# A two-layer token mixer with experts: the second convolution as one run of strips, shared values, a re-split gate loop and re-tiled experts

## What was changed

In the second convolution the loop over images goes: all 64 strips are one sequence, loop passes no longer drain (the first eight blocks stand ahead of the loop, and each pass begins at block 8 of its own and ends with the first eight of the next). Masks at the image edges come from a table of eight passes. The window's keys are split into 112 and 84 instead of 98 and 98, so that the values of eight columns of keys serve two neighbouring blocks; one matmul of values a block is issued instead of two, into a ring of four.

```diff
-            with pe.Fori(0, B, 1) as b:
-                for g in range(2):
-                    for j in range(6):
-                        strip(b * NPROD + g, j, g)
-                with pe.Fori(0, LOOPS1, 1) as it:
-                    n = b * LOOPS1 + it
-                    for i in range(NB1 + 8):
+            for g in range(2):
+                for j in range(6):
+                    strip(g, j, g)
...
+            for i in range(HEAD):
+                turn_of(0, i)
+            with pe.Fori(0, LOOPS_ALL, 1) as n:
+                for i in range(HEAD, NB1 + HEAD):
+                    turn_of(n, i)
...
-                            for k in range(2):
-                                last = pe.matmul(value_ps[0:KHALF, C * k:C * k + C],
-                                                 xwin[v % SLOTS][:, BS * vc + WIN // 2 * k:BS * vc + WIN // 2 * (k + 1), :].rearrange("c k r -> c (k r)"),
-                                                 wv_sb[:], start=True, stop=True, skip_group_check=True)
+                    for k, col in enumerate((0, 1) if vc == 0 else (vc + 1,)):
+                        cols = min(BS, PADW - BS * col)
+                        last = pe.matmul(value_ps[0:cols * WIN, C * k:C * k + C],
+                                         xwin[v % SLOTS][:, BS * col:BS * col + cols, :].rearrange("c k r -> c (k r)"),
+                                         wv_sb[:], start=True, stop=True, skip_group_check=True)
...
                 if j < 2:
                     for r in range(ROWS):
-                        last = pe.transpose(strip_ps[:, W * r:W * r + W], xhat[:, ROWS * j + r, :], ident[:])
+                        last = pe.transpose(strip_ps[:, r:ROWS * W:ROWS], xhat[:, ROWS * j + r, :], ident[:])
```

```diff
-                    for r in range(GROWS):
+                    for r in range(GROWS // 2):
                         last = dve.tensor_scalar(xhat[:, r, :], xg[u][:, r, :], moments[:, r, 0:1], rstd[:, r:r + 1],
                                                  ALU.subtract, ALU.mult)
...
+                    act.wait_ge(shifted, s + 1)
+                    for r in range(GROWS // 2, GROWS):
+                        last = act.activation(xhat[:, r, :], xg[u][:, r, :], ACT.Identity, bias=shift[:, r:r + 1], scale=rstd[:, r:r + 1])
...
-                    pe.wait_ge(xT_ready, s)
-                    pe.wait_ge(logit_ready, s)
+                    pe.wait_ge(xT_ready, s + 1)
+                    pe.wait_ge(logit_ready, s + 1)
```

```diff
-                    sp.wait_ge(out_kept, g + 1)
+                    sp.wait_ge(pre_ready, g * 2)
+                    sp.wait_ge(out_summed, g * 2)
                     sp.dma_start(w1_sb[u][:], w1_g[bass.ds(g, 1), 0:C, :, :].rearrange("g d e h -> d (g e) h")).then_inc(w_loaded[u], 16)
-                    for e in range(EG):
-                        sp.dma_start(w2_sb[u][:, e], w2_g[bass.ds(g, 1), e, 0:HID, :].rearrange("g (k h) o -> h (g k) o", h=128)
+                    sp.dma_start(w2_sb[u][:].rearrange("h e k o -> h e (k o)"),
+                                 w2_g[bass.ds(g, 1), :, 0:HID, :].rearrange("g e (h k) o -> h (g e) (k o)", k=HC)).then_inc(w_loaded[u], 16)
...
-                    for e in range(EG):
-                        for k in range(HC):
-                            at = (e * HC + k) * B
-                            last = pe.matmul(hid_ps[:, at:at + B], w1_sb[u][:, e, 128 * k:128 * k + 128],
-                                             pooledT[:, bass.ds(g * EG + e, 1), :].rearrange("p e b -> p (e b)"),
-                                             start=True, stop=True, skip_group_check=True)
+                    for i in range(2):
+                        for j in range(4):
+                            last = pe.matmul(hid_ps[i][32 * j:32 * j + 32, :],
+                                             pooledT[:, g * EG + 4 * i + j, :],
+                                             w1_sb[u][:, 4 * i + j, :], start=True, stop=True, tile_position=(0, 32 * j),
+                                             skip_group_check=True)
+                        last.then_inc(hid_summed, 1)
+                    for i in range(2):
+                        pe.wait_ge(hid_ready, g * 2 + i + 1)
+                        pe.wait_ge(hidT_ready, g * 2)
                         for k in range(HC):
+                            last = pe.transpose(turn_ps[i][:, 128 * k:128 * k + 128], hid[i][:, k::HC], ident[:])
+                        last.then_inc(hid_turned, 1)
+                    for i in range(2):
+                        pe.wait_ge(hidT_ready, g * 2 + i + 1)
+                        pe.wait_ge(out_kept, g * 2)
+                        for k in range(HC):
+                            for j in range(4):
+                                last = pe.matmul(out_ps[i][32 * j:32 * j + 32, 0:C], hidT[i][:, k, 32 * j:32 * j + 32],
+                                                 w2_sb[u][:, 4 * i + j, k, :], start=(k == 0), stop=(k == HC - 1),
+                                                 tile_position=(0, 32 * j), skip_group_check=True)
+                        last.then_inc(out_summed, 1)
...
+            sp.wait_ge(out_kept, 2 * (E // EG))
+            for j in range(4):
+                sp.dma_start(out_hbm[:, j].rearrange("s b c -> b s c"), out_b[32 * j:32 * j + B]).then_inc(out_moved, 16)
+            sp.wait_ge(out_moved, 64)
+            sp.dma_start(out_e[:], out_hbm.rearrange("s j b c -> (s j) b c")).then_inc(out_moved, 16)
```

More of the change, by code:

```diff
@@ L628, in ffn_phase @@
         half = sb("half", [128, B * TOP])
-        xg = [sb(f"xg{i}", [128, GROWS, C]) for i in range(2)]
+        xg_all = sb("xg", [128, 2, GROWS, C])
+        xg = [xg_all[:, i] for i in range(2)]
         stats = sb("stats", [128, GROWS, 6])
@@ L1102 @@
 NB1 = BODY * NBC
+LOOPS_ALL = B * LOOPS1
+HEAD = 8
 SPAN = 2 * WIN - 1
@@ L1152, in conv1_phase @@
         probT = [sb(f"probT{i}", [128, PAIRS, 2, 128]) for i in range(2)]
-        value = [sb(f"value{i}", [128, 2, C]) for i in range(2)]
+        value = sb("value", [128, 4, C])
         attT = [sb(f"attT{i}", [128, 2, 2, BS * BS]) for i in range(2)]
@@ L1242, in _, with load, load_residual @@
                 load_bias(h2)
-            with sp.Fori(0, B, 1) as b:
-                def store(it, u):
-                    sp.wait_ge(z_added, (b * LOOPS1 + it) * (NB1 // 2) + (u + 1) * (NBC // 2))
+            def load(t, back=0):
+                sp.wait_ge(xhat_ready, t)
+                sp.dma_start(xs[:], x1_rows[:, bass.ds((t - back) * BS + first_row, BS), :]).then_inc(xs_loaded, 16)
+            def load_residual(t, u, before):
+                sp.wait_ge(x2_stored[u % 2], before)
+                for h in range(2):
+                    for r, src in enumerate(block_rows(x1, t * BS + first_row, h)):
+                        p = h * BS * BS + r * BS
+                        sp.dma_start(xres[u % 2][p:p + BS], src).then_inc(xres_loaded[u % 2], 16)
@@ L1247, in store, with pass_of @@
+            for t in range(3):
+                load(t)
+            load_residual(0, 0, 0)
+            def pass_of(n, is_last):
+                for u in range(BODY):
+                    t = n * BODY + u
+                    load(t + 3, 1 if is_last and u == BODY - 1 else 0)
+                    load_residual(t + 1, u + 1, n * (BODY // 2 * 256) + (u + 1) // 2 * 256)
+                    sp.wait_ge(z_added, n * (NB1 // 2) + (u + 1) * (NBC // 2))
                     for h in range(2):
-                        for r, dst in enumerate(block_rows(x2, b * H + it * (BODY * BS) + u * BS, h)):
+                        for r, dst in enumerate(block_rows(x2, t * BS, h)):
@@ L1271, in _ @@
+            with sp.Fori(0, LOOPS_ALL - 1, 1) as n:
+                pass_of(n, False)
+            pass_of(LOOPS_ALL - 1, True)
+            sp.wait_ge(xs_loaded, (B * STRIPS_B + 3) * 16)
+            sp.wait_ge(xres_loaded[0], (B * STRIPS_B // 2 + 1) * 256)
             for u in range(2):
@@ L1317, in queries @@
                                    bcast(bcast(pair_scale[:], 2, 2), 3, BS * BS), ALU.mult).then_inc(q_ready, 1)
-            with pool.Fori(0, B, 1) as b:
-                for g in range(2):
-                    done = b * NPROD + g
+            for g in range(2):
+                strip_scale(g)
+                pool.wait_ge(strip_kept, g * 6 + 2)
+                edges(xwin, g, 0 if g else None)
+                pool.wait_ge(strip_kept, g * 6 + 4)
+                edges(kwin, g, 0 if g else None).then_inc(edges_ready, 1)
+                if g == 1:
+                    for k in range(QPIECES):
+                        queries(0, k)
@@ new lines, in turn_of @@
+            def turn_of(n, i):
+                m = lag(i, 2)
+                if m is not None:
+                    pool.wait_ge(inv_ready, n * NB1 + m + 1)
+                    pool.tensor_tensor(prob[m % 4][:], prob[m % 4][:], bcast(inv[m % 4][:], 2, NKEY), ALU.mult
+                                       ).then_inc(prob_ready, 1)
```

(166 more changed lines are left out.)

390 lines of the change are left out of this document (96 added, 294 removed).

## What the kernel has to compute

```
x = x + conv0(layernorm(x))      # outlook attention, 3 x 3 (not touched)
x = x + experts0(layernorm(x))
x = x + conv1(layernorm(x))      # 8 x 8 query blocks, 14 x 14 windows of keys, 8 heads of 16,
                                 # softmax(q k + position bias) v, projection
x = x + experts1(layernorm(x))
# experts: each of 64 experts takes its 8 best tokens of an image (softmax over all 16384 tokens),
# pools them with their probabilities, then 128 -> 512 -> gelu -> 128,
# and adds the result, weighted, to those 8 tokens
```

## The kernel as it stood

| what | value |
|---|---|
| time, median of 3 runs | 9226.78 us (9221.49 to 9232.55) |
| the profiled execution, its own time | 9221.83 us |
| its span | 9220.1 us |
| mean granted TensorE clock | 0.854 |
| busy: PE, DVE, ACT, POOL | 81%, 69%, 53%, 31% |
| second convolution | about 4320 us to 8330 us, 1024 blocks |
| last expert phase | about 8330 us to the end |
| in it: gate loop; expert groups | 8349 to 8784 us; 8894 to 9121 us |
| median issue to landing of 2,048 KB of expert weights | 8.0 us |

### Profiler output for the unedited kernel

The page is one execution under the profiler, slowest core; times in us unless marked ns, Lnnn a source line. Parts: engine busy times, 40 slices in busy tenths (PEclk is TensorE's granted clock), DMA queues, the critical chain, the costliest instruction groups (busy, mean ns, idle before and its releaser), DMA issues. The chain is left out here.

```text
span 9220.1 us, 369245 instructions
## 1 busy us (share of the span) xinstructions
PE 7440.9 (81%) x141914; PEld 5663.8 (61%) x141914; DVE 6360.1 (69%) x22166; ACT 4884.0 (53%) x15035; POOL 2844.0 (31%) x2469
## 2 busy tenths in 40 slices
PE   6888888888888866393998979897989899895658
PEld 5667776776677742292666656665666566662248
DVE  8888887888878879802666656665666566668941
ACT  3444444444444433200887868786878688783300
POOL 0000000000000012202665656564656556562211
PEclk9999999999999975555999989998999899995555
DMA  3333333333333332330111111011111111112232
GB/s 79 92 93 89 93 92 92 91 92 91 93 91 87 94 85 80 84 109 17 27 25 34 25 32 30 23 31 26 30 30 30 29 27 25 34 25 69 82 99 65
DMA packets 1115597, 563.39 MB, mean 61 GB/s; under 512 B 455664, under 2 KB 1077812, under 8 KB 1113840
## 3 DMA queue, kind: packets, MB, share of 16 engines
q1 hardware_dynamic: 1109744, 535.27, 22.8%
q0 software_dynamic: 4096, 4.17, 0.2%
HBM read 375.83 MB, written 162.33 MB: 58 GB/s over the span
## 5 line engine op out<-in xcount | busy, mean ns | idle before, releaser
L1342 POOL TENSOR_TENSOR c_prob<-c_prob,c_inv 128x784 f32<-128x784 f32 x1024 | 1530.3, 1494 | 1487.0 <-DVE c_inv L1457 1487.0
L1539 ACT ACTIVATE c_prob<-c_score,c_low 128x196 f32<-128x196 f32 x4096 | 1815.4, 454 | 88.0 <-DVE c_low L1397 88.0
L528 PE MATMUL c_v_ps<-c_wv,c_xT 128*32 128x128 f32 x39168 | 1432.5, 283 | 163.4 <-issue 162.9
L440 ACT ACTIVATE c_V<-c_v_ps 128x512 f32<-128x512 f32 x1224 | 734.6, 600 | 1563.2 <-PE c_v_ps L528 1561.3
L528 PEld LDWEIGHTS c_v_ps<-c_wv,c_xT 128*32 128x32 f32 x39168 | 1170.0, 114 | 415.3 <-issue 290.3
L225 DVE TENSOR_TENSOR c_band<-c_A,c_mask 128x2016 f32<-128x2016 f32 x612 | 1365.6, 2250 | 0.6 <-DMA c_A<-att_hbm 0.6
L1579 PE MATMUL c_probT_ps<-c_ident,c_prob 128*98 128x128 f32 x8192 | 1137.4, 283 | 0.0
L1579 PEld LDWEIGHTS c_probT_ps<-c_ident,c_prob 128*98 128x98 f32 x8192 | 873.8, 130 | 239.8 <-issue 216.8
L1457 DVE RECIPROCAL c_inv<-c_total 128x4 f32<-128x4 f32 x1024 | 179.6, 175 | 1158.2 <-ACT c_prob L1539 634.3
L1527 ACT ACTIVATE c_probT<-c_probT_ps 98x512 f32<-98x512 f32 x1024 | 613.0, 599 | 582.8 <-PE c_probT_ps L1579 582.8
L1397 DVE CUSTOM_DVE_ANT_0 c_score<-c_score_ps,c_bias_in 128x196 f32<-128x196 f32 x3072 | 906.6, 351 | 0.0
(11 more groups left out here) (203 smaller groups left out, 12532.8 us busy)
## 6 DMA issues: line engine op xcount, KB each, us to landing
att_hbm<-c_att SPq DMA_DIRECT2D x136, 648.0 KB
c_A<-att_hbm SPq DMA_DIRECT2D x1088, 72.0 KB, 2.3
c_xs<-x SPq DMA_DIRECT2D x72, 512.0 KB, 4.6
c_xin<-xp SPq DMA_DIRECT2D x69, 512.0 KB, 5.8
c_xres<-xp SPq DMA_DIRECT2D x68, 512.0 KB
x<-c_xout SPq DMA_DIRECT2D x68, 512.0 KB
f_xg<-x SPq DMA_DIRECT2D x68, 512.0 KB, 4.1
f_xg<-out SPq DMA_DIRECT2D x68, 512.0 KB, 4.0
```

The source lines that it names most:

```text
L440: act.activation(dst.rearrange("p j c -> p (j c)"), v_ps[f % 2][:], ACT.Copy).then_inc(v_kept, 1)
L528: last = pe.matmul(v_ps[f % 2][32 * p:32 * p + 32, C * t:C * t + C], xT[slot - 2][di][:, 4 * j + dj:4 * j + dj + 4, :].rearrange("c w r -> ...
L1342: pool.tensor_tensor(prob[m % 4][:], prob[m % 4][:], bcast(inv[m % 4][:], 2, NKEY), ALU.mult).then_inc(prob_ready, 1)
L1539: last = act.activation(prob[m % 4][:, p, :], score[m % 2][:, p, :], ACT.Exp, bias=low[m % 4][:, p:p + 1], scale=-1.0, accum_out=total[m % ...
```

## A guess before measuring

TensorE was taken to bound the second convolution and the experts, mostly VectorE the gate loop. Savings of 490 us (values 285, drains about 205), 125 (gate) and 60 (experts) sum to 675 us, so 8550 us, range 8430 to 8700.

## Measured

Change in run time: -5.4%.

| | before | changed |
|---|---|---|
| time, median | 9228.37 us (4 runs, 9221.49 to 9232.55) | 8732.55 us (4 runs, 8710.83 to 8738.99) |
| span of the profiled execution | 9220.1 us | 8735.5 us |

The ratio is 0.9461, 95% interval 0.9447 to 0.9475: 496 us less. It was forecast at 8550 us with a range of 8430 to 8700 us; the direction was right, but the kernel took 183 us longer than forecast.

The account below looks back on a forecast made before the run.

Parts of the forecast that it names:

- TensorE is the limit ... the value matmuls ... 0.30 us a block ... 285 us: Second convolution: TensorE sets the pace, so dropping nearly half the value matmul time saves 0.30 us a block, 285 us counted.
- The forecast's own slower case: Waits hold the block, gate step stays, expert loads run in series; only 205 us of draining saved: about 9260 us, slower 0.02.
- Drains, 20 us at a pass end and 42 us at an image end, 205 us: Second convolution: four pass-end and three image-end drains go, with some lower-load time around them, saving about 205 us.
- The gate loop, 0.95 us a step, 125 us: Gate loop: with less VectorE work a step falls from 6.54 to 5.6 us, saving 125 us over 136 steps.
- The experts, 25 us a group in series, 60 us in both phases: Expert phases: 11 us chain, but seven of eight weight loads in series, 186 against 227 us; 30 us saved a phase.

## Looking back

### Why the prediction was wrong

**The main cause of the 496 us is that the second convolution no longer drains and starts again.** A kernel with that phase alone in the new form, and with both value matmuls still issued, took 8887.5 us, 336 us less than before. In the traces of before and of the changed kernel, four ends of a pass inside an image cost 23 to 26 us each before and three ends of an image 68 to 71 us, against 4.1 to 6.5 us at each of seven begins of a pass after: 306 us went and about 38 came. The end of the phase gives some 10 back, as eight more turns run there. That leaves 258 us. The time of a plain strip (16 blocks, with no begin or end of a pass or image in them) fell by 0.8 us, 51 us over 64 strips. The sum is 309 us, and the phase lost 310.6 us. The two expert phases lost 190 us in the traces. A kernel with all of the change and both value matmuls took 8715.5 us, 172 us less than the one with the second convolution alone.

Point by point:

- *"TensorE is the limit ... the value matmuls ... 0.30 us a block ... 285 us": wrong, and the step that failed.* The busy time that went was 0.21 us a block, since one matmul alone takes about 0.4 us where two together took 0.64. The larger error is that none of it reached the end: with the value matmul put back, issued twice, the changed kernel took 8715.5 us, ratio 0.9459 to before against 0.9461. TensorE's share of over 95% was read as the limit. It was a limit, but a ring of waits of the same length lay beside it. The projection z and the strips of keys and queries share a bank, one of the pieces of the memory that TensorE writes its results into. A strip's matmuls wait until VectorE has added z, behind its bias and minimum; z waits until ScalarE has copied the strip; and the next scores come behind. Two blocks took 7.17 us before, all TensorE work end to end, and 7.16 us after with idle stretches. At the turning of a strip's first rows TensorE sat idle 2.0 us before as after, behind VectorE's norming. The forecast's own slower case, a block held by its chain of waits, came true for this term.

  TensorE through two blocks, scores to scores, first before and then in the changed kernel:

```profile
5007.29 0.61 PE L1568 MATMUL c_score_ps<-c_kwin,c_q_pair 32*128 32x196 f32 x8
...
5013.18 1.35 PE L1593 MATMUL c_strip_ps<-c_xwin,c_wq 128*128 128x512 f32 x2
5014.46 0.61 PE L1568 MATMUL c_score_ps<-c_kwin,c_q_pair 32*128 32x196 f32 x8
```

```profile
4882.74 0.61 PE L1605 MATMUL c_score_ps<-c_kwin,c_q_pair 32*128 32x196 f32 x8
...
4888.62 1.35 PE L1631 MATMUL c_strip_ps<-c_xwin,c_wk 128*128 128x512 f32 x2 [0.23 <-DVE c_xres L1493]
4889.90 0.61 PE L1605 MATMUL c_score_ps<-c_kwin,c_q_pair 32*128 32x196 f32 x8
```

- That the bank is the cause was shown by moving z alone into unused columns of a score bank: 8568.9 us, 164 us less than the changed kernel, and a plain strip of 53.3 instead of 55.8 us. About 0.6 of these 2.5 us a strip are the lower clock behind the 2 us wait, which went with the wait. With z there, a second value matmul costs 78 us, where it cost nothing. It still is not the 200 us of its busy time; TensorE's waits on VectorE are left, 13 us in the 350 us from 4910 to 5260 us; that they are what holds every second turn is not shown.
- *Drains, 20 us at a pass end and 42 us at an image end, 205 us: low by a fifth.* They were read from windows of 100 us as busy time that was missing. But matmuls at the lower clock are busy longer for the same work: the windows at an image end, granted 0.72 and 0.56, held 377 matmuls where a plain 100 us holds 1092, so by this count some 65 us of work was missing and not 42 (an estimate). Measured from score to score an image end cost 68 to 71 us, and all of it together, less what the new form costs, 258 us.
- *A term that was missing.* At equal TensorE work a plain strip fell from 56.6 to 55.5 us. About half of that is the turned rows' new order in their bank (the other half was not tried), by which ScalarE's copy takes 0.73 instead of 1.05 us: with the old order and the values twice, the kernel took 8756.7 us, 41 us more. This fits the ring: a copy off TensorE counted, TensorE's own work did not. Sharing the values also made ScalarE's copy of them 0.11 us a block shorter; no run took that back, so whether sharing helped by this way is open.
- *The gate loop, 0.95 us a step, 125 us (136 steps of 0.95 us are 129): high by a fifth.* A step went from 6.49 to 5.73 us, 0.76 us, 103 us over both phases. VectorE now waits 0.47 us a step for GpSimd's `rstd`, where it waited 0.30, and four rows on ScalarE take 1.65 us where VectorE's four take 1.1.
- *The experts, 25 us a group in series, 60 us in both phases: right in its mechanism.* The groups are 23.8 us apart, 15.3 of them load; from the first group to the first use of the results it was 185.7 us instead of 231.0, 45 us a phase. Letting the loads go ahead by one group brought 164 us, so the wait alone put them in series, where two buffers would have let a load run beside the arithmetic. The arithmetic of a group fell from 28.4 to about 8 us. The Trainium skill's page "TensorEngine Tiling (Array Packing)", under "When to Use Tiling", names this swap of the operands with four column tiles for a small free dimension; this case's trace agrees, with the first layer's matmuls at 57.9 us where they had 220.7.

In sum: 285 us forecast for the values and nothing found; 53 us more from the drains, 51 from the shorter strips, 22 less in the gate loop, 30 more in the experts, and a first convolution that was 16 us longer in the profiled run. That is 189 us too little gained, and the profiled runs say 190 (675 forecast, 484.6 measured).

The Trainium skill's page "PSUM — Partial Sum Buffer", in its section on bank collisions, asks that accesses of two engines be guarded by bank and quarter of the partitions, or more simply by bank, and not by address. By that rule z in a strip's bank has to wait for the strip's reader though they share no result, which is the ring here; that guards between z and strips were the cost, the 164 us agree. What would happen without guards no run here shows. The Trainium skill's page "Perfetto Trace Analysis", in "Identifying the Most-Contended Engine", warns that TensorE's matmul busy share is not a good measure of how close a kernel is to the roofline. This case's traces agree in so far as the share did not tell what saved work would bring: 95% busy before and 92% after in 100 us, with plain strips of 56.6 and 55.8 us.

### What to carry to other kernels

A share of 95% busy shows that an engine is near its limit, not that it is the only one: before counting on saved work, walk one period from instruction to instruction and look for a ring through the other engines that is as long. Where two results share a bank, each inherits the waits of the other's readers; a free corner in a bank whose turn is elsewhere in the period can be worth more than the work saved. For two buffers, check that a load waits for the user before the last: a count that is one group too high makes a series of them. Its sign here was TensorE's wait of 15 us for the weights in every group.

### What the runs showed of the hardware that was not expected

After 2.0 us without a matmul, in a stretch granted 1.00, TensorE went on at the lower of its two clock levels for part of the next 4 to 5 us (mean granted clock 0.67 and 0.57 in two such windows). Turnings that take 1.08 us took 1.68 us. This came in some strips and not in others, in 27 of 48 plain strips before and in 33 of 56 after: the turn of the scores behind such a wait took 4.8 us or 3.5 us before, and strips 57.1 or 55.9 us. With z apart the wait there is 0.8 us, no wait in a plain strip is longer than 1.0 us, the slower turnings do not come in plain strips, and all 56 of these took 53.2 to 53.3 us.

The clock does not hide a gain from the shared values: the plain strips without such a slow stretch took 56.0 us on average before, 55.2 us in the changed kernel, and 55.1 us with the value matmul issued twice.

The windows of the kernel before around one such place:

```profile
4925.00:4929.00 4.00, 2.02 (x33) 1.44 (x32) 3.50 (x17) 2.52 (x11) 2.07 (x2) 1.00 0.01 2
4929.00:4933.00 4.00, 4.00 (x37) 3.06 (x34) 1.97 (x10) 2.88 (x9) 2.07 (x2) 0.57 0.00 2
4933.00:4937.00 4.00, 4.00 (x52) 3.09 (x52) 2.83 (x12) 3.01 (x14) 2.57 (x2) 1.00 0.04 8
```

The second of them is busy in full and holds 37 matmuls where the third holds 52. A wait of 2 us cost up to 1.3 us more in this way.
